# State-space stage of a vision tower: convolution folded into projection matmuls, work at the change of sequence and the second log series moved to other engines, output weights merged

## The diff under test

The input weights of the projection are multiplied on chip with the four taps of the convolution, and the two output weights with each other; this is done in an earlier stage (the attention of block 2) by GpSimd, TensorE and ScalarE. In the state-space stage the convolution is then four accumulated matmuls per chunk and sequence, with 64 rows each, and ScalarE applies bias and SiLU straight from PSUM. The low-rank product of both sequences goes to one PSUM bank, VectorE copies it and makes the three bf16 parts for both at once, and six DMAs put them in their rows. VectorE evaluates the series of the logarithm for sequence 0 alone; for sequence 1 ScalarE and GpSimd evaluate it between states of sequence 0, and VectorE only selects (after eight states). At the change of sequence ScalarE copies the sum out of PSUM, GpSimd multiplies it with the gate and computes the output of the first token, and the skip term of sequence 1 is added after its first two states. The output is one projection, and that of sequence 0 is issued ahead of the last products. The core of the diff:

```diff
-            keep_clock(chip, pc[:, 1], 8)
+            pe.wait_ge(s_ws, 6)
+            nc.tensor.transpose(pc[:, 0, 0:128], ws[:, :], chip.w("ident")).then_inc(s_wt, 1)
+            chip.need(pe, 4)
+            nc.tensor.transpose(pc[0:64, 0, 128:256], chip.w("a3_wout"), chip.w("ident")).then_inc(s_wt, 1)
+            keep_clock(chip, pc[:, 1], 4)
+            pe.wait_ge(s_wts, 2)
+            for k in range(4):
+                last = nc.tensor.matmul(pc[:, 0, 128 * k:128 * k + 128], wst[:, :], taps[:, k], start=True, stop=True)
+            last.then_inc(s_wk, 1)
+            keep_clock(chip, pc[:, 1], 2)
+            pe.wait_ge(s_wks, 1)
+            nc.tensor.matmul(pc[:, 0, 0:64], wot[:, :], chip.w("a3_wlin", rows=64, cols=64), start=True, stop=True
+                             ).then_inc(s_wo, 1)
+            keep_clock(chip, pc[:, 1], 1)
...
+            for b in range(NB):
+                nc.gpsimd.tensor_copy(ws[64 * b:64 * b + 64], chip.w("a3_win", rows=64, row0=64 * b, first=128 * b, cols=128)
+                                      ).then_inc(s_ws, 1)
+            pool.wait_ge(s_ws, NB)
+            for k in range(4):
+                nc.gpsimd.tensor_scalar(taps[:, k], chip.w("ident"), chip.w("a3_convw", first=k, cols=1), None, ALU.mult
+                                        ).then_inc(s_ws, 1)
...
+            sp.wait_ge(s["parts"], 1)
+            for part, (t, ready) in enumerate(((high, s["high"]), (mid, s["mid"]), (third, s["third"]))):
+                sp.wait_ge(ready, 1)
+                for b in range(NB):
+                    sp.dma_start(bcp[32 * part:32 * part + 32, b], t[64 * b:64 * b + 32, :]).then_inc(s["parts_in"], 16)
...
+            def conv(c):
+
+                for k in (3, 2, 1, 0):
+                    lag = 3 - k
+                    to, at = (lag, 0) if c == 0 else (0, c * CH - lag)
+                    for b in range(NB):
+                        half = slice(64 * b, 64 * b + 64)
+                        last = nc.tensor.matmul(bank[b][:, c, to:CH], chip.wconv[half, k], chip.xl[half, at:at + CH - to],
+                                                start=(lag == 0), stop=(k == 0), skip_group_check=True)
+                        if k == 0:
+                            last.then_inc(s["conv"], 1)
...
+            for c in range(NCH):
+                conv(c)
+                if c:
+                    pe.wait_ge(s["xc"], NB * c)
+                    low_rank(c - 1)
+            for c in range(NCH):
+                if c == 2:
+                    pe.wait_ge(s["xc"], NB * NCH)
+                for b in range(NB):
+                    gate_in(b, c)
+            low_rank(2)
+            pe.wait_ge(s["wdt"], 2)
...
+            keep_clock(chip, pc[:, 1], 12)
...
+            pe.wait_ge(s["parts"], 1)
+            pe.wait_ge(s["parts_in"], 16 * 3 * NB)
...
             for b in range(NB):
                 if b:
-                    pe.wait_ge(s["yo"], b)
-                for half in range(2):
-                    nc.tensor.matmul(y_bank[:, half], ddp[:, :], main(xc[:, b], half), start=True, stop=False,
-                                     skip_group_check=True)
-                with pe.Fori(0, n_s // 2 - 1) as i:
+                    for k in range(2):
+                        spread_b(b, 1, k)
+                        spread_c(b, 1, k)
+                        if k == 0:
+                            pe.wait_ge(s["y_kept"], b)
+                        add_up(b, 0, k, k == 0)
+                    skip_term(b, False)
+                with pe.Fori(b, n_s // 2 - 1) as i:
                     for k in range(2):
                         spread_b(b, i + 1, k)
                         spread_c(b, i + 1, k)
                         add_up(b, i, k)
...
+            pe.wait_ge(s["yo"], 1)
+            pe.wait_ge(s["first_out"], 8)
+            pe.wait_ge(s["scan"], n_s * NB - 1 + 2)
+            pe.wait_ge(s["c_sb"], n_s * NB + 1)
+            for c in range(NCH):
+                out_project(0, c)
+            add_up(NB - 1, n_s // 2 - 1, 0)
...
-            for b, c in bc:
-                pe.wait_ge(s["yo"], 1)
-                if b:
-                    pe.wait_ge(s["last_yo"], min(c + 1, 2))
-                nc.tensor.matmul(pb[64 * b:64 * b + 64, c, 0:CH], chip.w("a3_wout"), chunk(u[:, b], c),
-                                 start=True, stop=True).then_inc(s["wout"], 1)
-            for c in range(NCH):
-                pe.wait_ge(s["wout_sb"], c + 1)
-                nc.tensor.matmul(pa[:, c, 0:CH], chip.w("a3_wlin"), chunk(m1, c), start=True, stop=True).then_inc(s["wlin"], 1)
+            pe.wait_ge(s["first_out"], 8 * NB)
+            for c in range(NCH):
+                pe.wait_ge(s["last_yo"], min(c + 1, 2))
+                out_project(1, c)
...
+            def series(n):
+
+                if n == 0:
+                    nc.scalar.activation(ser[:, :], t1[:, 1], ACT.Square, bias=consts[:, 0:1]).then_inc(s["series"], 1)
+                elif n == 1:
+                    nc.scalar.activation(n1[:, :], t1[:, 1], ACT.Square, scale=0.5).then_inc(s["series"], 1)
+                elif n == 2:
+                    nc.scalar.activation(ser[:, :], ser[:, :], ACT.Identity, bias=consts[:, 1:2]).then_inc(s["series"], 1)
...
+                        decay(b, i, k)
+                        if b == 1 and (i, k) == (1, 0):
+                            act.wait_ge(s["summed"], n_s + 2)
+                            nc.scalar.activation(xc[:, 0, 1:NTOK], y_at, ACT.Copy).then_inc(s["y_kept"], 1)
+                        rows_c(b, i, k)
+                        if b == 0:
+                            series(2 * i + k - 1)
...
+            def series(n):
+
+                if n == 0:
+                    pool.wait_ge(s["series"], 3)
+                    nc.gpsimd.tensor_tensor(ser[:, :], ser[:, :], n1[:, :], ALU.mult).then_inc(s["series_sum"], 1)
+                else:
+                    pool.wait_ge(s["series_sum"], 1)
+                    nc.gpsimd.tensor_tensor(n1[:, :], t1[:, 1], ser[:, :], ALU.subtract).then_inc(s["series_sum"], 1)
...
+            def first_output(b):
+
+                pool.wait_ge(s["h0"], b + 1)
+                done = s["first_out"]
+                nc.gpsimd.tensor_tensor(hc0[:, b], h0[:, b], bc0[:, b, 1], ALU.mult).then_inc(done, 1)
+                nc.gpsimd.tensor_tensor(y0[:, b:b + 1], xc[:, b, 0:1], chip.w("a3_dp"), ALU.mult).then_inc(done, 1)
+                for n, half in enumerate((8, 4, 2, 1)):
+                    pool.wait_ge(done, 8 * b + 2 + n)
+                    nc.gpsimd.tensor_tensor(hc0[:, b, 0:half], hc0[:, b, 0:half], hc0[:, b, half:2 * half], ALU.add
+                                            ).then_inc(done, 1)
+                pool.wait_ge(done, 8 * b + 6)
+                nc.gpsimd.tensor_tensor(y0[:, b:b + 1], y0[:, b:b + 1], hc0[:, b, 0:1], ALU.add).then_inc(done, 1)
+                pool.wait_ge(done, 8 * b + 7)
+                nc.gpsimd.tensor_tensor(u[:, b, 0:1], y0[:, b:b + 1], z[:, b, 0:1], ALU.mult).then_inc(done, 1)
...
+            for i in range(SECOND_AT + 2):
+                product(0, i, 0)
+                if i == SECOND_AT - 2:
+                    series(0)
+                if i == SECOND_AT - 1:
+                    series(1)
+                if i == SECOND_AT:
+                    pool.wait_ge(s["log_done1"], 1)
+                    pool.wait_ge(s["dt_pos"], NB)
+                    nc.gpsimd.tensor_tensor(dt[:, 1], dt[:, 1], u[:, 1], ALU.add).then_inc(s["dt_done1"], 1)
+                if i == SECOND_AT + 1:
+                    pool.wait_ge(s["dt_done1"], 1)
+                    nc.gpsimd.tensor_tensor(u[:, 1], dt[:, 1], xc[:, 1], ALU.mult).then_inc(s["u1"], 1)
+                product(0, i, 1)
...
+            for i in range(4):
+                product(1, i, 0)
+                if i == 1:
+                    pool.wait_ge(s["y_kept"], 1)
+                    nc.gpsimd.tensor_tensor(u[:, 0, 1:NTOK], xc[:, 0, 1:NTOK], z[:, 0, 1:NTOK], ALU.mult).then_inc(s["yo"], 1)
+                if i >= 2:
+                    first_output(i - 2)
...
+            v.wait_ge(s["cleared"], 1)
+            for c in range(NCH):
+                v.wait_ge(s["dbl"], c + 1)
+                for b in range(NB):
+                    rows = slice(64 * b, 64 * b + 48)
+                    nc.vector.tensor_copy(chunk(dbl[rows, :], c), pc[rows, c % 2, 0:CH]).then_inc(s["dbl_sb"], 1)
+            v.wait_ge(s["dbl_sb"], NB * NCH)
+            nc.vector.tensor_copy(high[:, :], dbl[0:96, :]).then_inc(s["high"], 1)
+            v.wait_ge(s["high"], 1)
+            nc.vector.tensor_tensor(rem[:, :], dbl[0:96, :], high[:, :], ALU.subtract).then_inc(s["rem"], 1)
...
+            def second_log():
+
+
+                small = t1[:, 1].bitcast(mybir.dt.uint32)
+                v.wait_ge(s["log"], 2)
+                v.wait_ge(s["series_sum"], 2)
+                steps.settle(v, nc.vector.tensor_scalar(small, t1[:, 1], SERIES_BELOW, None, ALU.is_lt))
```

(139 more changed lines are left out.)

126 lines of the change are left out of this document (46 added, 80 removed).

## The computation

```python
xz = x @ W_in.T
xs, z = jnp.split(xz, 2, axis=-1)
xp = jnp.pad(xs, ((0, 0), (D_CONV - 1, 0), (0, 0)))          # D_CONV = 4
xc = sum((xp[:, k:k + N, :] * conv_w[:, k] for k in range(D_CONV))) + conv_b
xc = jax.nn.silu(xc)
dt, Bm, Cm = jnp.split(xc @ W_x.T, [DT_RANK, DT_RANK + D_STATE], axis=-1)
dt = jax.nn.softplus(dt @ W_dt.T + b_dt)
dA = jnp.exp(dt[..., None] * -jnp.exp(A_log))
dBx = dt[..., None] * Bm[:, :, None, :] * xc[..., None]
# scan over tokens: h = dA_t * h + dBx_t ; y = einsum('bds,bs->bd', h, c_t)
y = (y + Dp * xc) * jax.nn.silu(z)
h = (y @ W_out.T) @ W_lin.T + b_lin
h = _ln(h + x, ln1_g, ln1_b)
out = _ln(h + relu(h @ W_exp.T + b_exp) @ W_sq.T + b_sq, ln2_g, ln2_b)
```

## Where the time went without the edit

| what | value |
|---|---|
| time, median of 3 | 562.38 us (559.89 to 564.07) |
| profiled execution | 563.5 us, of which the profile spans 561.0 us |
| VectorE busy from 316.0 to 358.5 us (preparation) | 35.55 us of 42.50 |
| VectorE busy from 358.5 to 416.2 us (states of sequence 0) | 55.53 us of 57.70 |
| VectorE busy from 416.2 to 432.2 us (change of sequence) | 11.03 us of 16.00 |
| VectorE busy from 432.2 to 482.9 us (rest of the states) | 48.69 us of 50.70 |
| GpSimd busy from 358.5 to 416.2 us | 35.35 us |
| ScalarE busy from 358.5 to 416.2 us | 35.69 us |

### One profiled run, no edit

The page is one execution under the profiler, slowest core; times in us unless marked ns, Lnnn a source line. Parts: engine busy times, 40 slices in busy tenths (PEclk is TensorE's granted clock), DMA queues, the critical chain, the costliest instruction groups (busy, mean ns, idle before and its releaser), DMA issues. The chain is left out here.

```text
span 561.0 us, 6257 instructions
## 1 busy us (share of the span) xinstructions
PE 468.3 (83%) x2000; PEld 224.5 (40%) x2008; DVE 315.4 (56%) x447; ACT 277.3 (49%) x393; POOL 130.5 (23%) x100
## 2 busy tenths in 40 slices
PE   2989999998899899787899976488785877798994
PEld 2355544443465443334543534133322332355340
DVE  0052431325525435583337579899996999736344
ACT  1074575561362663613571696366651666175740
POOL 0000100000000047200200003466663666300067
PEclk9999899999899899996899999699996999998998
DMA  7920019200000094200000200000000000000390
GB/s 284 421 97 1 1 32 225 51 1 0 2 0 0 7 208 93 100 0 0 1 1 0 77 0 0 0 1 0 0 0 1 0 0 0 0 1 0 83 226 35
DMA packets 13153, 27.33 MB, mean 49 GB/s; under 512 B 1392, under 2 KB 11392, under 8 KB 12232
## 3 DMA queue, kind: packets, MB, share of 16 engines
q1 hardware_dynamic: 12732, 26.94, 16.7%
q10 hardware_dynamic: 396, 0.07, 0.1%
HBM read 26.28 MB, written 0.72 MB: 48 GB/s over the span
## 5 line engine op out<-in xcount | busy, mean ns | idle before, releaser
L1742 POOL TENSOR_TENSOR a3pr<-a3hst,a3cs 128x1024 f32<-128x1024 f32 (+1 forms) x32 | 74.8, 2336 | 51.7 <-DVE a3hst L1827 36.5
L1561 PE MATMUL psum<-a3pr,small 128*128 128x512 f32 x124 | 61.6, 619 | 21.5 <-POOL a3pr L1742 21.4
L1827 DVE TENSOR_TENSOR_SCAN a3hst<-a3da,a3h,psum 128x1024 f32<-128x1024 f32 x32 | 75.1, 2347 | 4.2 <-DVE psum L1823 0.2
L1694 ACT ACTIVATE a3cs<-psum 128x1024 f32<-128x1024 f32 x32 | 32.7, 1023 | 46.3 <-POOL a3pr L1742 33.5
L864 POOL TENSOR_TENSOR h<-h,f1ge 128x342 f32<-128x342 f32 x24 | 20.4, 849 | 139.8 <-DVE f1ge L907 137.3
L824 ACT ACTIVATE f0hs<-psum,f0slab 128x684 f32<-128x684 f32 x48 | 37.8, 827 | 25.0 <-PE psum L739 24.7
L199 PE MATMUL psum<-small 128*128 128x342 f32 x134 | 44.6, 474 | 1.4 <-PEq L665 1.4
L215 ACT ACTIVATE sq<-psum 128x342 f32<-128x342 f32 x30 | 13.7, 455 | 64.2 <-PE psum L164 62.8
L1561 PEld LDWEIGHTS psum<-a3pr,small 128*128 128x128 f32 x124 | 21.4, 191 | 51.8 <-POOL a3pr L1742 36.2
L1823 DVE TENSOR_TENSOR psum<-a3u,psum 128x1024 f32<-128x1024 f32 x32 | 38.7, 1209 | 5.1 <-remote 4.7
L739 PE MATMUL psum<-xl,f0slab 64*128 64x342 f32 x192 | 37.9, 512 | 1.9 <-ACT f0hs L824 1.2
(11 more groups left out here) (342 smaller groups left out, 772.4 us busy)
## 6 DMA issues: line engine op xcount, KB each, us to landing
f0gs<-f_gate_rows SPq DMA_DIRECT2D x10, 342.0 KB, 9.4
f1gs<-f_gate_rows SPq DMA_DIRECT2D x10, 342.0 KB, 9.4
f3gs<-f_gate_rows SPq DMA_DIRECT2D x10, 342.0 KB, 9.0
xt<-x_dram SPq DMA_DIRECT2D x2, 1152.0 KB, 8.3
f0slab<-f_slab_dram SPq DMA_DIRECT2D x1, 1804.0 KB, 19.5
xt<-x_dram SPq DMA_DIRECT2D x2, 896.0 KB, 13.1
f2slab<-f_slab_dram SPq DMA_DIRECT2D x1, 1350.0 KB, 5.9
f1slab<-f_slab_dram SPq DMA_DIRECT2D x1, 1032.0 KB, 24.7
```

What stands on the lines that cost most here:

```text
L1561: last = nc.tensor.matmul(y_bank[:, half], chip.w("ident"), pr[:, k, 512 * half:512 * half + 512], start=False, stop=False, skip_group_che ...
L1694: nc.scalar.activation(cs[:, k], c_at, ACT.Copy).then_inc(s["c_sb"], 1)
L1742: nc.gpsimd.tensor_tensor(pr[:, k, 0:n], hst[:, k, 0:n], cs[:, k, 0:n], ALU.mult).then_inc(s["prod"], 1)
L1827: nc.vector.tensor_tensor_scan(hst[:, k], da[:, k], b_at[k], h0[:, b, bass.ds(2 * i + k, 1)], ALU.mult, ALU.add).then_inc(s["scan"], 1)
```

## Forecast, written ahead of the run

VectorE was taken to set the pace, a product and a scan per state, about 3.6 us. The terms summed as 562.4 - 11 - 8 - 2.5 + 3.5 + 1 = 545.4 us; predicted 545.5 us, range 539 to 552.

## Measured

Run time went down by 2.8%.

The changed kernel takes 547.34 us (median of 4, 544.33 to 548.95) where the one before takes 562.73 us; the ratio is 0.9718, 95% interval 0.9683 to 0.9753. The forecast was 545.5 us in a range of 539 to 552. The profiled execution took 548.95 us and its profile spans 547.2 us.

The account below looks back on a forecast made before the run.

Parts of the forecast that it names:

- Preparation: Time before the first state's product in the state-space stage: first state at about 347.5 instead of 358.56, a gain of 11 us.
- the second series: Logarithm series and select of sequence 1, leaving VectorE's work before the first state: 8.4 us, from 344.89 to 353.31.
- The convolution's matmuls: Before the first state, TensorE gets 48 convolution instructions of 64 rows; eight take 1.42 us, so about 8.6 us.
- Change of sequence: Switch from sequence 0 to 1: two products 12.2 us apart where 3.6 is normal; 8 of 8.6 us come back.
- Way out: End of the stage: the first residual add waits 2.61 us for a copy and second projection; 2.5 us go.
- Paid back between states: Costs among the states: 3.5 us for VectorE's mask and select of sequence 1, 1 us for GpSimd's extra work.
- The select of sequence 1: VectorE's mask and select between states: 1.30 us for the select plus a mask that may wait for GpSimd, 3.5 us.
- GpSimd's extra work: Between states: the operations added to GpSimd delay a state or two, costing 1 us.
- Earlier stages: Weight products in the earlier stage fill time in which TensorE kept its clock up with dummy matmuls, costing 0.
- The way to a slower kernel: 64-row matmuls not overlapping, late DMAs, GpSimd holding up scans around the switch: about 569 us; chance of slower 0.02.

## Afterwards

### Why the prediction was right

The main cause of the 15.4 us gain (562.73 to 547.34 us) is twofold, and both parts are time in which VectorE, which sets the pace of the stage, stood still, stood behind GpSimd, or did what others can do. The preparation became 12.1 us shorter (42.6 to 30.5 us), and the stop at the change of sequence went, 8.5 us. With 3.2 us gained on the way out and 5.3 us paid back between states the stage is 18.5 us shorter, where 17 were forecast. A second measurement of the same two kernels gave 18.4 us (563.72 to 545.35). In the profile of the first, the stages outside this one took 4.7 us more than in the kernel before.

- **Preparation, forecast 11, measured 12.1 us: a good total of two parts that were both off, so in part luck.** The forecast put 8.4 us on the second series, which leaves 2.6 us net for the convolution and all else, and it did not add these up. With the second series alone put back on VectorE the preparation was 5.5 us longer; with the convolution alone put back it was 5.8 us longer, some 1.7 of them a lower clock of TensorE in that kernel (an estimate: its low-rank product took 3.99 us at a granted clock of 0.50, 2.3 at the rate of the changed kernel). Of the series' 8.4 us, 1.9 were an operation standing behind GpSimd (2.57 us instead of 0.70). GpSimd no longer prepares sequence 1, and so that wait is gone even with the series put back (0.69 us). The forecast read this wait but not its like in three other operations of VectorE, 4.8 us together. They are gone too, and in their place stand the copies and the split for both sequences and 2.96 us of waiting for DMAs. The two measured parts add up to 11.3 of the 12.1 us; both put back together was not tried.
- **The convolution's matmuls** came at 0.15 us per instruction instead of the assumed 0.18. An estimate for such a form can be checked with a row of the kernel before: its projection with all 128 rows took 3.69 us for 12 instructions, 0.31 us each, so two 64-row matmuls share the time of one. The Trainium skill ("TensorE: Matmul & The Clock Gate", Part 3 on packing small matmuls) says that matmuls on different row groups of the array run concurrently; the trace agrees, 0.15 against 0.31 us.
- **Change of sequence, forecast 8, measured 8.5 us.** With the old order alone put back, the stretch was 15.73 us instead of 7.25, and the kernel 9.5 us slower (554.83 to 545.35). The stop has two halves. VectorE itself computed the first output of sequence 0 and multiplied the sum with the gate, 4.0 us, of which 1.9 were one small operation standing behind GpSimd's product (2.13 us instead of 0.22). Then it idled 4.73 us: TensorE could not start the next sum until the old one was read, and VectorE's next product needed that TensorE's spreads be through. TensorE, idle for 6.74 us by then, took 3.78 us for the skip term at a granted clock of 0.50, the lower of its two levels (1.2 GHz); the changed kernel takes 1.88 us for it at 1.00 (2.4 GHz). So some 1.9 us of the stop were the clock (an estimate, 3.78 less 1.88). The forecast had the size from the distance of two products and named neither the wait behind GpSimd nor the clock.
- **Way out, forecast 2.5, measured 3.2 us.** The copy and the second projection went, and with them the wait of 2.61 us ahead of the residual add. The rest comes earlier: the gating of the sum begins 5.6 us behind the last product instead of 6.8. What of the 3.2 us belongs to the merged weights and what to the earlier projection of sequence 0 was not separated.
- **Paid back between states, forecast 4.5, measured 5.3 us: the term that was sized wrongly, and its split was wrong too.** The select of sequence 1 was put at 3.5 us and GpSimd's extra work at 1 us. The select alone cost 5.0 us, and GpSimd's work delayed nothing else by more than 0.3 us. Of the 5.0 us, 0.9 were a wait for the series from GpSimd, 2.06 the mask standing behind a product of GpSimd (2.75 us instead of 0.69), and 2.0 the two operations. With the mask made in the preparation nothing was gained: the select then took 3.38 us instead of 1.3, behind the same product.
- **What the sum hid.** The second series was counted as 8.4 us of gain in the preparation and 3.5 us of cost later, 4.9 us net. With the series put back on VectorE the kernel took 543.8 us where the changed one took 545.4, which is within the intervals; the stretches are sharper, 5.5 us longer preparation against 5.1 us shorter states. Moving the series bought nothing (0.3 us), and the total came near because the rest of the preparation was worth more than the forecast gave it.
- **Earlier stages, forecast 0.** In the compared profiles the changed kernel was 4.1 us late when the state-space stage began. In a second execution it was 0.4 us early (315.6 us, before 316.0), and the kernel before with the weight products alone ran at a ratio of 1.001 (0.9983 to 1.0037). Seven profiles have the weight products. In five the attention of block 2 and its experts took 83.8 to 84.0 us, at a granted clock of 1.00 over 40 us of the experts; in two, that of the comparison among them, 85.7 and 86.9 us at 0.91. The one profile without the products has 83.4 us at 0.96. The stages ahead of these, the same code in all eight, took from 231.0 to 234.7 us. So the products cost some 0.5 us at most by these stretches, and the rest of the 4.1 us is a difference between executions that the same code shows too; why the granted clock differs between them stays open.
- **The way to a slower kernel** needed the 64-row matmuls not to overlap, late DMAs and scans held up by GpSimd. The first and the third did not happen: 0.15 us for each 64-row matmul, and products of VectorE 3.6 to 3.65 us apart around the change of sequence but for one distance of 4.1. The DMAs did leave VectorE idle for 2.96 us ahead of the first series.

### What to carry to other kernels

Price a moved operation at both ends: taken out of a preparation it gains what the chain behind it doesn't hide (5.5 of 6.6 us here), and put between the steps of a saturated engine it costs its own time plus the collision with the neighbour that runs there (5.0 us for 2.0 us of work). Look for the place where the pacing engine reads a buffer that others need back; here a copy by an engine with slack (1.0 us on ScalarE), with the small operations around it moved to GpSimd and TensorE's next work put ahead of it, freed 8.5 us. Such a stop can cost twice, as TensorE, having idled, came back at the lower clock here. Look for short operations with long times: one column took 2.13 us because another engine was at work. And compare stages by their own start and end: a few us of drift in unchanged stages say nothing about the change.

### What the runs showed of the hardware

- VectorE's mask (one input and output in SBUF) and select (mask and data in SBUF) waited for a running GpSimd product: 2.75 instead of 0.69 us and 3.38 instead of 1.3 us. So did, in the kernel before, a multiply-add of one column with its operands in SBUF, 2.13 instead of 0.22 us. The states' product and scan, which read one operand from PSUM, took the same with GpSimd busy as without: 1.21 to 1.24 and 2.35 us. The Trainium skill ("SBUF — State Buffer", section "SBUF: two separate sides") says that VectorE and GpSimd share a pair of ports that one of them holds for a whole instruction, where VectorE works in a two-port mode, or has two SBUF inputs while GpSimd reads SBUF. The runs agree: with the mask gone, the select inherited the wait (3.38 us).
- The same instructions of the experts of block 2 ran at a mean granted clock of 0.91 in one execution of the changed kernel and 1.00 in another, and the time up to the state-space stage differed by 4.5 us (320.1 and 315.6 us) for the same program.
- After idling, TensorE ran at the lower of its two levels (1.2 GHz, granted clock 0.50): after 6.74 us, four matmul instructions of the skip term in 3.78 us against 1.88 at 1.00; after 3.56 us, a low-rank product of twelve instructions in 3.99 us, and behind it, still at 0.50, twelve 16-row instructions in 5.06 us against 2.65 where it had been kept busy (1.00).
